# Attention and LSTM group loops of a graph-transformer layer written out group by group

## The chip, the cores and the metric

The kernel runs on one core of a Trainium2 chip. The metric is device time in microseconds for one execution, taken as the median of several runs. TensorE is called PE here, VectorE DVE, ScalarE ACT, GpSimd POOL; SP is the engine that issues the plain DMAs.

## What is computed

The input is x (6250 nodes of 256 features) and 106,250 edges (source, destination), sorted by destination. The layer adds three branches:

```python
xn = _layernorm(x)
# gnn: sum of neighbours, two products, one LSTM step
agg = jax.ops.segment_sum(xn[src], dst, num_segments=N)
h = jax.nn.relu(agg @ W_rel + b_rel + xn @ W_root)
i, f, g, o = jnp.split(h @ W_ih.T + b_ih + b_hh, 4, axis=-1)
gnn = (jax.nn.sigmoid(o) * jnp.tanh(jax.nn.sigmoid(i) * jnp.tanh(g))) @ W_fc + b_fc
# mix: linear attention with 8 heads, two layer norms, an MLP of 1024
q_phi, k_phi = _phi(xn @ Wq + bq), _phi(xn @ Wk + bk)
out = (q_phi @ kv) * z            # kv, z: sums of k_phi over all nodes
y = _layernorm(xn + out @ Wo + bo, ln1_g, ln1_b)
mix = _layernorm(y + jax.nn.relu(y @ W1 + b1) @ W2 + b2, ln2_g, ln2_b)
x = x + gnn + mix
# ffn: a mixture of two of eight experts, one routing for all nodes
x = x + ffn(_layernorm(x))
```

Products are in float32; the LSTM and expert weights are split in a high and a low float32r part, which makes three products of one.

## The kernel before

Five stages follow each other, each a block with one instruction stream per engine and a barrier at its end: front_phase (layer norm, a transposed copy of xn, keys, the attention sums), mix_phase (attention and MLP), rest_phase (LSTM weights), gnn_phase (the LSTM branch), and the two expert stages. The change touches mix_phase and gnn_phase.

**Groups.** Both work on groups of GN = 500 nodes, four tiles of SUB = 125. There are GROUPS = 12 whole groups and one of TAIL = 2 tiles. On ACT, DVE and PE the first group is written out, `body(0, GS, first=True)`, groups 1 to 11 are a loop of the engine (`Fori`, 11 passes), and the short last group is written out again. POOL has a loop of 14 passes in mix_phase and one of 12 in gnn_phase, SP one of 10 and one of 11. In an engine's loop g is a register. Every address with g in it (`bass.ds(g * GN, GN)`) and every wait value with g in it (`PRE + g * NP + s + 1`) is computed by instructions of the engine's own sequencer; PRE = 16 keeps these values positive.

**Edges.** The sum over neighbours runs beside both stages. POOL gathers rows of the table of xn by indirect DMA (line 665 in mix_phase, line 1291 in gnn_phase) into a ring of RING = 4 slots, 4 gathers of 128 rows each for one slot; the indices are copied to `stage` every four slots (lines 654, 1279). DVE builds a one-hot matrix of destinations (`one_hot`, lines 803, 1369), PE multiplies rows by it into psG (`sum_edges`, lines 977, 1520), and DVE adds the result to a window of accT (`add_window`, lines 820, 1386). The start of the window is data: `load_bases` (line 810) reads four bases into registers of DVE. Eight such sums belong to a group.

**Order in mix_phase.** `mix_order` is one list of steps which all engines walk through. For group g the steps on which the prediction speaks are, in the order of PE: t0 (four transposes of ya into psX, line 1011), an edge sum, t1 (the same for the other two tiles, which waits until ACT has saved t0 as x1T, line 732), then w1 products (line 1018, wait for x1T) mixed with the queries of group g + 1 (line 946), the divisors (line 953) and edge sums, then the two attention products "wo" of group g + 1 (line 963), then the w2 products (line 1030). These write the same banks psN and so wait for DVE's ya sum of the attention product (`attention_sum`, line 840). On DVE, after ACT's second pair of exponentials (lines 685, 686), stand qphi (827), the output steps of the group before (797, 798), one-hots and window adds, two reciprocals with their multiplies (832, 834), the residuals (901, 902), the output steps again and then line 840.

**Order in gnn_phase.** `order` is its list. For each of four column blocks PE computes three gates (line 1560, 12 products each), with an edge sum after 8 of the 12 gates; then the hidden layer of group g + 1 (lines 1530, 1533) and the last product (line 1572). Each edge sum waits for its gathered rows; a ring slot is gathered anew when its sum is done.

Of the kernel before, what the change touches and what calls it, by code (L numbers as in the profile page):

```python
# [51 lines left out]
GROUPS = N // GN  # L52
# [503 lines left out]
def mix_phase(nc, io, sb, psum, sem, slot_taken, stats_taken, gathered, xnT, accT, ident, src_t, dst_rel, base_i, iota_w,  # L556
# [7 lines left out]
    with ExitStack() as ctx:  # L564
# [57 lines left out]
        def _(sp):  # L622
            def load(g, ns):

                sp.wait_ge(wo_saved, PRE + g * NP)
                sp.dma_start(xng[:, 0:ns, :], xn_dram[bass.ds(g * GN, ns * SUB), :].rearrange("(j p) d -> p j d", p=SUB)
                             ).then_inc(xn_in, 16)

            def store(g, ns):
                sp.wait_ge(s1_ready, PRE + g * NP + ns // 2)  # L630
                sp.dma_start(s1_dram[bass.ds(g * GN, ns * SUB), :].rearrange("(j p) d -> p j d", p=SUB),
                             yb[:, 0:ns, :]).then_inc(s1_out, 16)
                sp.wait_ge(s1_out, g * 16 + 16)
                sp.sem_inc(s1_stored, 1)
# [4 lines left out]
            load(1, GS)  # L639
            with sp.Fori(1, GROUPS - 1) as g:  # L640
                load(g + 1, GS)
                store(g - 1, GS)
# [6 lines left out]
        def _(pool):  # L649
# [19 lines left out]

            with pool.Fori(0, GROUPS + 2) as g:  # L670
                body(g)

        @block.scalar
        def _(act):
# [74 lines left out]
            body(0, GS, first=True)  # L749
            with act.Fori(1, GROUPS) as g:  # L750
                body(g, GS)
# [5 lines left out]
        def _(dve):  # L757
# [164 lines left out]
            body(0, GS, first=True)  # L922
            with dve.Fori(1, GROUPS) as g:
                body(g, GS)
# [10 lines left out]
        def _(pe):  # L935
# [101 lines left out]
            body(0, GS, first=True)  # L1037
            with pe.Fori(1, GROUPS) as g:
                body(g, GS)
# [117 lines left out]
def gnn_phase(nc, io, sb, psum, sem, slot_taken, stats_taken, gathered, accT, ident, zsum, z_mv, src_t, dst_rel, base_i, iota_w,  # L1157
# [8 lines left out]
    with ExitStack() as ctx:  # L1166
# [79 lines left out]
        def _(sp):  # L1246
# [20 lines left out]
            load_x(0, GN)  # L1267
            with sp.Fori(0, GROUPS - 1) as g:
                body(g, GS, GN)
# [4 lines left out]
        def _(pool):  # L1274
# [20 lines left out]

            with pool.Fori(0, GROUPS) as g:
                body(g)

        @block.scalar
        def _(act):  # L1300
# [44 lines left out]
            body(0, GS, first=True)  # L1345
            with act.Fori(1, GROUPS) as g:
                body(g, GS)
# [5 lines left out]
        def _(dve):  # L1353
# [138 lines left out]
            body(0, GS, first=True)  # L1492
            with dve.Fori(1, GROUPS) as g:
                body(g, GS)
# [9 lines left out]
        def _(pe):  # L1504
# [75 lines left out]
            body(0, GS, first=True)  # L1580
            with pe.Fori(1, GROUPS) as g:
                body(g, GS)
# [399 lines left out]
```

## Time and profile before

| | us |
|---|---|
| median of 3 runs | 1871.78 |
| lowest and highest of them | 1869.13, 1876.97 |
| the profiled execution | 1881.77 |
| its span, first to last instruction | 1880.0 |
| PE busy | 1658.5 (88%) |
| DVE busy | 1076.0 (57%) |
| POOL busy | 1048.1 (56%) |
| ACT busy | 621.4 (33%) |

The profile is one execution, ten microseconds longer than the median. Busy time counts compute and gather instructions; register, branch and semaphore instructions are not in it. The attention loop runs from about 255 to 748 us of the span, the LSTM loop from about 887 to 1517.

### The profile page before, as it was taken

To read this page: it belongs to the slowest core of one execution; us is meant where nothing else is said; L and a number is where in the kernel's file an instruction comes from. 1 tells how busy PE (TensorE), PEld (TensorE's weight loads), DVE (VectorE), ACT (ScalarE), POOL (GpSimd) and SP (SyncE) were. 2 spreads that over 40 slices of the span, in tenths; PEclk is the share of its full clock that TensorE was granted. 3 is DMA by queue.
4 is the path that set the end of the run, shared out by engine and by line. 5 is a ranking of instruction groups with operands and counts; after the bars stand their busy time and mean duration, and the time that the engine had idled before them with its cause. 6 is when DMAs were issued, how large, how long until landed. Compare 5 with 4: busy or idle time off the path is not lost. (4 is left out here: it accounts for less than half of the span.)

```text
span 1880.0 us, 31832 instructions
## 1 busy us (share of the span) xinstructions
PE 1658.5 (88%) x9842; PEld 1251.0 (67%) x9842; DVE 1076.0 (57%) x2749; ACT 621.4 (33%) x1131; POOL 1048.1 (56%) x1062
## 2 busy tenths in 40 slices
PE   5883699999999999469999999999999974999996
PEld 4771466666666666347777777787777763888885
DVE  7764466666666666333343443343443343899998
ACT  3540233333333333132322222322223223544453
POOL 3234777777776777355665555655556302566553
PEclk9996799999999999779999999999999996999998
DMA  6653334444444433352443333433334202011111
GB/s 211 234 177 115 112 110 117 119 119 122 119 120 116 124 116 106 99 182 82 122 122 108 93 109 99 133 111 103 102 100 116 83 28 78 22 44 44 48 47 47
DMA packets 113531, 200.11 MB, mean 106 GB/s; under 512 B 15594, under 2 KB 82000, under 8 KB 113232
## 3 DMA queue, kind: packets, MB, share of 16 engines
q0 software_dynamic: 39936, 109.11, 20.4%
q1 hardware_dynamic: 73551, 90.47, 14.8%
q8 instruction: 22, 0.36, 0.1%
q14 instruction: 22, 0.17, 0.0%
HBM read 160.62 MB, written 38.89 MB: 106 GB/s over the span
## 5 line engine op out<-in xcount | busy, mean ns | idle before, releaser
L1291 POOL DMA_INDIRECT g_ring<-table_dram,g_stage x384 | 384.1, 1000 | 283.8 <-PE psG L1520 165.6
L665 POOL DMA_INDIRECT ring<-table_dram,stage x448 | 438.8, 980 | 166.1 <-issue 126.0
L1560 PE MATMUL psF<-h_split,w_ih 128*128 128x500 f32 (+1 forms) x1872 | 437.4, 386 | 2.0 <-DVE h_split L1403 2.0
L1560 PEld LDWEIGHTS psF<-h_split,w_ih 128*128 128x128 f32 x1872 | 334.2, 188 | 62.1 <-DVE h_split L1403 2.5
L1783 POOL TENSOR_TENSOR hg_split<-hg,hg_split 128x500 fp32r<-128x500 f32 (+1 forms) x104 | 145.2, 1406 | 124.4 <-ACT hg_split L1811 113.2
L1018 PE MATMUL psF<-x1T,w 128*128 128x500 f32 (+1 forms) x416 | 188.5, 587 | 14.8 <-ACT x1T L732 14.8
L1030 PE MATMUL psN<-w,ffh 128*125 128x256 f32 x800 | 184.2, 386 | 14.0 <-DVE ya L840 14.0
L1030 PEld LDWEIGHTS psN<-w,ffh 128*125 128x125 f32 x800 | 148.9, 190 | 39.3 <-issue 18.1
L1896 PE MATMUL psF<-z_split,e 128*128 128x500 f32 (+1 forms) x624 | 149.3, 385 | 15.9 <-DVE z_split L1826 15.9
L1907 PE MATMUL psN<-e,hg_split 128*125 128x512 f32 x400 | 145.4, 401 | 5.3 <-POOL hg_split L1783 4.1
L1386 DVE TENSOR_TENSOR accT<-accT,psG 128x80 f32 x96 | 22.9, 239 | 213.6 <-PE psG L1520 193.2
L1018 PEld LDWEIGHTS psF<-x1T,w 128*128 128x128 f32 x416 | 78.5, 194 | 96.5 <-issue 88.5
L1896 PEld LDWEIGHTS psF<-z_split,e 128*128 128x128 f32 x624 | 112.0, 191 | 37.1 <-issue 16.0
L1530 PE MATMUL psF<-xT_tile,w_root 128*128 128x500 f32 x208 | 97.4, 591 | 34.7 <-DMA xT_tile<-xT_dram 34.7
L977 PEld LDWEIGHTS psG<-oh,ring 128*128 128x128 f16 x1792 | 61.9, 97 | 78.8 <-issue 64.2
L1909 PE MATMUL psN<-e,hg_split 128*125 128x256 f32 x400 | 112.5, 281 | 0.0
L1403 DVE TENSOR_TENSOR h_split<-hx,h_split 128x500 fp32r<-128x500 f32 x52 | 35.9, 691 | 121.3 <-ACT h_split L1320 121.3
L742 ACT ACTIVATE ffh<-psF,colb 128x500 f32<-128x500 f32 (+1 forms) x104 | 68.7, 661 | 107.2 <-PE psF L1018 106.3
L1533 PE MATMUL psF<-acc_split,w_rel 128*128 128x500 f32 x312 | 99.7, 455 | 0.0
L1334 ACT ACTIVATE gi<-psF,gnn_cols 128x500 f32<-128x500 f32 (+1 forms) x52 | 34.5, 663 | 185.6 <-PE psF L1560 185.6
L1810 ACT ACTIVATE hg<-psF,e1b 128x500 f32<-128x500 f32 (+1 forms) x104 | 69.0, 663 | 79.4 <-PE psF L1896 64.1
L977 PE MATMUL psG<-oh,ring 128*128 128x40 f16 x1792 | 63.7, 181 | 34.4 <-DMA ring<-table_dram,stage 28.1
(190 smaller groups left out, 2647.0 us busy)
## 6 DMA issues: line engine op xcount, KB each, us to landing
ring<-table_dram,stage POOLq DMA_INDIRECT x448
xin<-in_x SPq DMA_DIRECT2D x7, 896.0 KB, 6.0
xn_dram<-xnb SPq DMA_DIRECT2D x7, 896.0 KB, 7.7
table_dram<-xhl SPq DMA_DIRECT2D x7, 896.0 KB, 8.2
xT_dram<-xnT SPq DMA_DIRECT2D x7, 896.0 KB, 10.0
g_ring<-table_dram,g_stage POOLq DMA_INDIRECT x384
xng<-xn_dram SPq DMA_DIRECT2D x12, 500.0 KB
s_dram<-yb SPq DMA_DIRECT2D x12, 500.0 KB
```

The lines of the kernel that those rows point to most:

```text
L665: pool.indirect_dma_start(out=ring[:, r, c, :], out_offset=None, in_=io["table_dram"][:, :], in_offset=bass.IndirectOffsetOnAxis(ap=stage[ ...
L977: last = nc.tensor.matmul(psG[:, s % 2, k * W:(k + 1) * W], ring[:, s % RING, c, cut:cut + P], oh[:, s % OH, c, :], start=(c + part == 0), ...
L1018: last = nc.tensor.matmul(psF[:, bank, 0:n], w1[:, k, s * P:(s + 1) * P], x1T[:, k, 0:n], start=(k == 0), stop=(k == K2 - 1))
L1030: last = nc.tensor.matmul(psN[0:SUB, p, s % 2, :], ffh[:, k, s * SUB:(s + 1) * SUB], w2[:, k, :], start=(k == 0), stop=(k == FF // P - 1))
L1291: pool.indirect_dma_start(out=ring[:, r, c, :], out_offset=None, in_=io["table_dram"][:, :], in_offset=bass.IndirectOffsetOnAxis(ap=stage[ ...
L1530: nc.tensor.matmul(psF[:, m % F, 0:GN], w_root[:, k, m * P:(m + 1) * P], xT[:, k, :], start=(k == 0), stop=False)
L1533: last = nc.tensor.matmul(psF[:, m % F, 0:GN], w_rel[:, wp, k, m * P:(m + 1) * P], acc_s[:, xp, k, :], start=False, stop=(k == K2 - 1 and ...
L1560: last = nc.tensor.matmul(psF[:, pos % F, 0:n], w_ih[:, wp, k, x * DH + m * P:x * DH + (m + 1) * P], h_s[:, xp, k, 0:n], start=(k == 0 and ...
L1783: pool.tensor_tensor(h_s[:, 1, m, 0:n], hx[:, m % 2, 0:n], h_s[:, 0, m, 0:n].bitcast(F32), ALU.subtract).then_inc(h_low, 1)
L1896: last = nc.tensor.matmul(psF[:, m % F, 0:n], e1[:, wp, m // HM, k, (m % HM) * P:(m % HM + 1) * P], z_s[:, half, xp, k, 0:n], start=(k == ...
L1907: nc.tensor.matmul(psN[0:SUB, j, :], h_s[:, 0, m, j * SUB:(j + 1) * SUB], e2[:, m, :, :].rearrange("p t d -> p (t d)"), start=(m == 0), st ...
L1909: last = nc.tensor.matmul(psN[0:SUB, j, 0:D], h_s[:, 1, m, j * SUB:(j + 1) * SUB], e2[:, m, 0, :], start=False, stop=(m == TILES - 1))
```

## The change

Nine loops become Python loops, so that the program contains each group's instructions with numbers in place of registers: SP, POOL, ACT, DVE and PE in mix_phase (SP 10 passes, POOL 14, the others 11), and the same five in gnn_phase (SP 11, POOL 12, the others 11). The bodies, their order, the waits and the tiles stay. The loops of front, rest and expert stages are not touched.

```diff
@@ mix_phase: sync, gpsimd, scalar, vector, tensor
-            with sp.Fori(1, GROUPS - 1) as g:
+            for g in range(1, GROUPS - 1):
                 load(g + 1, GS)
                 store(g - 1, GS)
...
-            with pool.Fori(0, GROUPS + 2) as g:
+            for g in range(0, GROUPS + 2):
                 body(g)
...
-            with act.Fori(1, GROUPS) as g:
+            for g in range(1, GROUPS):
                 body(g, GS)
...
-            with dve.Fori(1, GROUPS) as g:
+            for g in range(1, GROUPS):
                 body(g, GS)
...
-            with pe.Fori(1, GROUPS) as g:
+            for g in range(1, GROUPS):
                 body(g, GS)
@@ gnn_phase: sync, gpsimd; scalar, vector and tensor as above
-            with sp.Fori(0, GROUPS - 1) as g:
+            for g in range(0, GROUPS - 1):
                 body(g, GS, GN)
...
-            with pool.Fori(0, GROUPS) as g:
+            for g in range(0, GROUPS):
                 body(g)
```

On PE near the start of a looped attention group, from the first edge sum over the second transposes to the first w1 product (ISA is a sequencer instruction: a register setting or a wait that stands alone), before:

```order
L968 ISA
L970 REGISTER_ALU [waits oh_ready]
L972 ISA [waits ag_added]
L977 MATMUL psG<-oh,ring 128x40 [waits gathered0]
L977 MATMUL psG<-oh,ring 128x40 x15
L1007 REGISTER_ALU
L1011 MATMUL psX<-ident,ya 128x125 [waits x1T_ready,x1_ready]
L1011 MATMUL psX<-ident,ya 128x125 x3
L1016 ISA [waits x1T_ready]
L1018 MATMUL psF<-x1T,w 128x500 [waits f_saved]
```

and the same steps in the changed kernel:

```order
L977 MATMUL psG<-oh,ring 128x40 [waits gathered0,ag_added,oh_ready]
L977 MATMUL psG<-oh,ring 128x40 x15
L1011 MATMUL psX<-ident,ya 128x125 [waits x1T_ready,x1_ready]
L1011 MATMUL psX<-ident,ya 128x125 x3
L1018 MATMUL psF<-x1T,w 128x500 [waits f_saved,x1T_ready]
```

The register work and the separate waits are gone; the waits stand with the product that needs them.

On DVE, at the second load of window bases in an attention group, between the first and the second reciprocal, before:

```order
L803 ISA [waits ag_ready]
L803 TENSOR_TENSOR oh<-dst_rel,iota_w 128x160
L810 REGISTER_ALU
L810 TENSOR_LOAD base_i
L810 ISA x8
L816 REGISTER_ALU
L820 ISA [waits ag_added,ag_ready]
L820 TENSOR_TENSOR accT<-accT,psG 128x2x40
L831 REGISTER_ALU
L832 RECIPROCAL ea<-eb 128x500 [waits f_saved]
```

and in the changed kernel:

```order
L803 TENSOR_TENSOR oh<-dst_rel,iota_w 128x160 [waits ag_ready]
L810 TENSOR_LOAD base_i
L810 ISA x8
L820 ISA [waits ag_added,ag_ready]
L820 TENSOR_TENSOR accT<-accT,psG 128x2x40
L832 RECIPROCAL ea<-eb 128x500 [waits f_saved]
```

The load and the window address computed from it stay, since they are data; the arithmetic on g goes.

On ACT, at the start of a looped attention group, where the transposes are saved, before:

```order
L750 UNCONDITIONAL_BRANCH
L750 ISA
L730 ISA [waits x_t]
L732 ACTIVATE x1T<-psX,colb 128x250 [waits f_ready]
L732 ACTIVATE x1T<-psX,colb 128x250
L728 REGISTER_ALU
L732 ACTIVATE x1T<-psX,colb 128x250 [waits f_ready,x_t]
```

and in the changed kernel:

```order
L732 ACTIVATE x1T<-psX,colb 128x250 [waits f_ready,x_t]
L732 ACTIVATE x1T<-psX,colb 128x250
L732 ACTIVATE x1T<-psX,colb 128x250 [waits f_ready,x_t]
L732 ACTIVATE x1T<-psX,colb 128x250
L742 ACTIVATE ffh<-psF,colb 128x500 [waits w2_ready,f_ready]
```

Both waits now stand at the first activation.

## Rows read from the trace of the kernel before

**Rows 1.** The page's busy times: us, share of the span, instructions.

```profile
PE 1658.5 (88%) x9842; PEld 1251.0 (67%) x9842; DVE 1076.0 (57%) x2749; ACT 621.4 (33%) x1131; POOL 1048.1 (56%) x1062
```

**Rows 2.** Busy times by stretch: attention loop, first LSTM group, LSTM loop; columns named.

```profile
core 0: us, PE busy (x) PEld busy (x) DVE busy (x) ACT busy (x) POOL busy (x), PEclk, DMA share, GB/s
300.00:700.00 400.00, 370.01 (x2317) 245.96 (x2316) 271.09 (x702) 135.21 (x234) 289.61 (x309) 1.00 0.41 118
833.76:889.47 55.71, 55.71 (x345) 43.12 (x345) 17.88 (x42) 15.17 (x24) 32.03 (x34) 1.00 0.34 99
887.00:1510.00 623.00, 615.57 (x3841) 476.97 (x3840) 247.18 (x666) 178.38 (x306) 340.95 (x356) 1.00 0.36 107
```

**Rows 3.** Timeline, PE, attention loop: start, us, instruction, count [idle before, releaser].

```profile
614.97 0.59 PE L1011 MATMUL psX<-ident,ya 125*128 125x125 f32 x4
615.40 0.56 PE L977 MATMUL psG<-oh,ring 128*128 128x40 f16 x16
616.84 0.62 PE L1011 MATMUL psX<-ident,ya 125*128 125x125 f32 x4 [0.88 <-ACT x1T L732]
618.64 1.94 PE L1018 MATMUL psF<-x1T,w 128*128 128x500 f32 x4 [1.18 <-ACT x1T L732]
...
644.63 3.69 PE L1030 MATMUL psN<-w,ffh 128*125 128x256 f32 x16 [1.27 <-DVE ya L840]
...
659.48 0.59 PE L1011 MATMUL psX<-ident,ya 125*128 125x125 f32 x4
```

**Rows 4.** What PE's edge sums of line 1520 waited for: us, times.

```profile
  DMA g_ring<-table_dram,g_stage: 7.4, 11
```

**Rows 5.** Timeline, ACT, the same attention group.

```profile
615.68 1.01 ACT L732 ACTIVATE x1T<-psX,colb 128x250 f32<-128x250 f32 x2 [5.97 <-PE psX L1011]
617.50 1.01 ACT L732 ACTIVATE x1T<-psX,colb 128x250 f32<-128x250 f32 x2 [0.80 <-PE psX L1011]
```

**Rows 6.** Timeline, PE and ACT, start of the last, written-out attention group.

```profile
748.49 0.59 PE L1011 MATMUL psX<-ident,ya 125*128 125x125 f32 x4
...
749.12 1.01 ACT L732 ACTIVATE x1T<-psX,colb 128x250 f32<-128x250 f32 x2 [5.94 <-PE psX L1011]
...
750.19 0.48 PE L1018 MATMUL psF<-x1T,w 128*128 128x250 f32 x1 [0.71 <-ACT x1T L732]
```

**Rows 7.** Timeline, DVE, attention loop, the chain to line 840.

```profile
627.76 0.68 DVE L827 SCALAR_TENSOR_TENSOR qphi<-ea,eb 128x500 f32<-128x500 f32 x1 [2.92 <-ACT eb L686]
...
633.97 0.32 DVE L803 TENSOR_TENSOR oh<-dst_rel,iota_w 128x160 f16<-128x160 f32 x1
635.37 0.24 DVE L820 TENSOR_TENSOR accT<-accT,psG 128x80 f32 x1 [1.08 <-issue]
635.52 3.27 DVE L832 RECIPROCAL ea<-eb 128x500 f32<-128x500 f32 x1
...
643.80 0.68 DVE L840 TENSOR_TENSOR ya<-psN,xng 125x512 f32<-125x512 f32 x1
```

**Rows 8.** Timeline, DVE, first, written-out attention group, the same load of bases.

```profile
230.85 0.32 DVE L803 TENSOR_TENSOR oh<-dst_rel,iota_w 128x160 f16<-128x160 f32 x1
231.94 0.24 DVE L820 TENSOR_TENSOR accT<-accT,psG 128x80 f32 x1 [0.77 <-issue]
```

**Rows 9.** Timeline, POOL: gathers and copies of indices, attention loop, then LSTM loop.

```profile
353.94 0.21 POOL L654 COPY stage<-src_t 128x16 int32 x1
...
397.13 0.21 POOL L654 COPY stage<-src_t 128x16 int32 x1
...
620.68 0.95 POOL L665 DMA_INDIRECT ring<-table_dram,stage  x1 [0.30 <-issue]
...
1008.16 0.95 POOL L1291 DMA_INDIRECT g_ring<-table_dram,g_stage  x1 [2.02 <-issue]
```

**Rows 10.** Timeline, PE, first attention group.

```profile
236.83 0.55 PE L977 MATMUL psG<-oh,ring 128*128 128x40 f16 x16 [0.35 <-DMA ring<-table_dram,stage]
```

**Rows 11.** DMA queue q8, 310 to 770, then 830 to 890: packets, MB, share.

```profile
q8 instruction: 1, 0.02, 0.0%
q8 instruction: 3, 0.05, 0.3%
```

More of the change, by code:

```diff
@@ L1345, in _ @@
             body(0, GS, first=True)
-            with act.Fori(1, GROUPS) as g:
+            for g in range(1, GROUPS):
                 body(g, GS)
@@ L1492, in _ @@
             body(0, GS, first=True)
-            with dve.Fori(1, GROUPS) as g:
+            for g in range(1, GROUPS):
                 body(g, GS)
@@ L1580, in _ @@
             body(0, GS, first=True)
-            with pe.Fori(1, GROUPS) as g:
+            for g in range(1, GROUPS):
                 body(g, GS)
```

## The prediction

> **What bounds the kernel now.** I began with the page's busy shares: TensorE (PE) leads with 88%, and no other engine is over 57% [rows 1]. The change touches only the attention stage and the LSTM stage, so next came the table of stretches. In the middle of the attention loop PE is busy 370.0 of 400.0 us, in the LSTM loop 615.6 of 623.0, both at a granted clock of 1.00, which is the 2.4 GHz level [rows 2]. Both loops are PE loops. An edit on another engine is worth what it takes out of a PE wait and no more.
>
> The timeline of PE then gives the waits of one attention group [rows 3]. The first transpose starts at 614.97 and that of the next group at 659.48, so a group takes 44.51 us. In it PE waits three times: 0.88 us before the second transposes and 1.18 before the first w1 product, both for ScalarE's x1T, and 1.27 before the first w2 product, for VectorE's ya. That is 3.33 us a group, 36.6 us in the 11 passes of the loop: all that the attention loop can give. In the LSTM loop PE waits only for gathered rows, 7.4 us in 11 waits [rows 4]. The rest of the 1880 us is not in loops that change. The question is how much of 36.6 + 7.4 us is register work.
>
> **What the change removes, by row.** The kernel contains both forms already: the first and the last group of each stage are written out, the middle ones loop. So most prices come from comparing like places.
>
> *ScalarE's wait for the transposes.* In the loop the instruction that waits for x_t is followed by another with the second wait; written out, both waits sit at the activation. First transpose start to ACT start: 614.97 to 615.68 in the loop, 0.71 us; 748.49 to 749.12 in the last group, 0.63 us [rows 5, 6]. Gain 0.08. For the second pair the loop shows only 0.04 us from the end of the transposes (616.84 + 0.62) to ACT at 617.50, so nothing is left to gain.
>
> *PE's wait for x1T.* ACT start to the next PE start: 1.16 (615.68 to 616.84) and 1.14 us (617.50 to 618.64) in the loop, 1.07 (749.12 to 750.19) written out [rows 3, 5, 6]. Gain 0.09 and 0.07. These with the first are 0.24 us a group, all on the path, since PE is stopped.
>
> *VectorE's chain to ya.* The third PE wait ends with the add on line 840. I followed VectorE back from it: the chain starts at 627.76, when ScalarE's second exponential pair is there, and runs to 644.48 without a wait, but for one hole of 1.08 us before the window add at 635.37 [rows 7]. There the kernel loads the next four window bases into registers; the load stays, but the address and wait arithmetic around it goes. One-hot start to add start: 633.97 to 635.37 in the loop, 1.40 us; 230.85 to 231.94 in the written-out first group, 1.09 us [rows 7, 8]. Gain 0.31. Elsewhere in the chain no row carries idle time, the last one at 643.80 neither, though there are register additions all along it: the sequencer works them off while the engine is busy.
>
> *PE's wait for ya.* Line 840 starts at 643.80 and PE at 644.63, 0.83 us later [rows 3, 7], with two register additions between the waits. No written-out group stops here, so I bound it: not below 0.00 gain, since two instructions go, and not above the 0.15 us between the add's end at 644.48 and PE's start. I take 0.08, what the other PE wait gave. After these savings PE still waits, so nothing else is late in their place: 0.80, 1.02 and 0.88 us remain of the three.
>
> *The way back of the loop on PE.* The first transposes after it, at 614.97 and 659.48, carry no idle time [rows 3]. What covers it is the work that PE still has queued from the group before. Nothing is booked; uncovered it would be at most a few additions of the kind priced above, 0.1 us a group. The Trainium skill ("Advanced Engine Details and Errata", Control Flow Timing) puts a compare-and-branch at about 108 ns; by it the 22 ways back of PE would give 2.4 us more.
>
> *POOL, SP.* Their loops go too. Gathers keep their pace: 0.95 us and 0.30 between them, fixed by the gather instruction [rows 9]. Register additions stand only between the four gathers of one ring slot and the next, and around the index copy, twice a group. SP's transfers in these stages are not what PE waits for.
>
> Sum for one attention group: 0.08 + 0.09 + 0.07 + 0.31 + 0.08 = 0.63 us, and 6.9 us for 11.
>
> **What is given back.** POOL needs 43.19 us for the gathers of one group (353.94 to 397.13) [rows 9], PE 44.51. With PE at 43.88 PE is still the slower one. But the stage starts with the ring empty, and shortly before the loop, at 236.83, PE still waits 0.35 us for gathered rows [rows 10]. From there POOL gains 44.51 - 43.19 = 1.32 us a group on PE now; in the changed kernel 0.69. I book the savings of the first looped group up to its own tight place (0.24 us) and all of the next (0.63) as lost to the gathers: 0.9 us back.
>
> **LSTM loop.** Written out, PE needs 55.71 us from 833.76 to 889.47 and is busy all of it [rows 2]; and looped groups are busy 615.6 of 623.0, where the 7.4 us missing are just the gather wait [rows 2, 4]. Register work on PE, ScalarE and VectorE is thus hidden here. What can move is the gather wait of 7.4 us. Its chain is PE's first edge sum, then 16 gathers at 1.25 us, then the landing. Only POOL's first reaction and the copy have register work. Bounds: 0 and 7.4 us; I take 0.5, nearest to the row of unchanged pace.
>
> **Sum.** 6.9 - 0.9 + 0.5 = 6.5 us. The profiled execution took 1881.8 us, so 1875.3 for it. The median of the runs shown is 1871.8, ten less; the waits are a property of the program, so I carry the difference over: **1865.3 us**, 0.35% less.
>
> **What the change adds: code.** Some 10 more groups of each stage must be brought in as instructions. The rows on DMA show it [rows 11]: from 310 to 770 us, over ten passes of the attention loop, queue q8 brought one packet of 16 KB; from 830 to 890 us, one written-out LSTM group, it brought three. So the loops run without new code, and the written-out form needs 3 packets per LSTM group. An attention group has 2317 / 400 x 44.51 = 258 matmuls against 345 in the LSTM stretch [rows 2], so about 2: some 50 more in all. The 0.3% share of 16 engines in 60 us is 2.9 us for three packets, 0.96 us each. Cover: PE is busy 55.71 of 55.71 us in a stretch in which such packets arrived [rows 2, 11]. If the cover holds, the cost is zero, as booked. The Trainium skill ("Runtime: NRT & Kernel Launch", Instruction fetch mechanics) says that the next page is fetched while the current one runs, mostly hidden, and that a taken branch can leave that window and stall; by this rule too the longer code is free here.
>
> **Rivals.**
> 1. *The gather wait shrinks as well.* If POOL's registers cost as much as those around VectorE's load (0.3 to 0.4 us) on each LSTM group, most of the 11 waits shrink, up to the whole 7.4. For: 7.4 us in 11 waits is 0.7 us each, so a small shift ends most of them. Against: POOL's fixed pace. With 4 to 7.4 us more, 1858 to 1861. A variant comes from the same section of the skill: a back-edge that leaves the window would cost a fetch. As a mechanism here it would be 22 passes x 0.96 us = 21 us, so 1851; the single packet in ten passes speaks against it. Chance 0.17 for both, of it 0.02 for the variant.
> 2. *The time comes back.* PE stays tied to the gathers for more groups than two, or VectorE's hole is set by the base load in the later groups as well. Then the three small terms stay, 11 x 0.24 = 2.6 us, less up to 0.9: about 1870. For: POOL has only 0.69 us a group in hand once PE is at 43.88, and now and then POOL pauses for 2.02 us between two gathers [rows 9]. Chance 0.16.
> 3. *Slower: code arrives late.* Each page that isn't there when the one before ends stops PE. Wholly uncovered, 50 x 0.96 = 48 us, 1913. It turns the gain into a loss from 6.5 / 50 = 0.13 us a page, and into one of 0.5% (9.4 us) from 0.32 us a page. For: in the loops gathers take the same DMA engines (pages and gathers meet 50 times instead of a few). Against: the zero idle time of the row above, with gathers running. Chance 0.12; where late, I expect 1882 to 1895.
>
> **How the numbers follow.** Forecast 0.55, rivals 0.17, 0.16, 0.12. The runs before lie from 1869.1 to 1877.0, so a measurement tells about 0.5%, 9.4 us, from no change; the forecast's gain is under that, but the spread carries it over in one case of five: 0.11. Faster 0.17 + 0.11 = 0.28; same 0.44 + 0.16 = 0.60; slower 0.12. The range takes in rivals 1 and 2 and the bounds of the sum, 1857 to 1875; late code is left out.
>
> **What would show it.** In the profile after: PE waits of about 0.80, 1.02 and 0.88 us in each attention group, a group of 43.9 us; VectorE's hole near 0.77; more packets on q8 in both stages, 2 to 3 per group, with no PE idle beside them; an LSTM group within 0.1 us of before. I am wrong if PE idles with no releaser near a packet, if the third wait stays at 1.27, or if the gather wait changes by more than 2 us in all.

## Result: 7 us less, and the profile after

| | before | changed |
|---|---|---|
| median, 18 runs each, us | 1875.81 | 1868.71 |
| lowest and highest | 1869.13, 1880.68 | 1865.17, 1872.93 |
| the profiled execution, its span | 1881.77, 1880.0 | 1871.02, 1869.2 |

The ratio is 0.9962, 95% interval 0.9951 to 0.9973: the change takes 5 to 9 us. The page of the changed kernel, first its busy times as in [rows 1], then two of its DMA queues:

```profile
PE 1650.9 (88%) x9842; PEld 1244.9 (67%) x9842; DVE 1071.3 (57%) x2748; ACT 621.9 (33%) x1131; POOL 1057.4 (57%) x1062
...
q8 instruction: 71, 1.16, 0.3%
q14 instruction: 53, 0.43, 0.1%
```

Before, the whole execution had 22 packets on q8 and 22 on q14. The work is the same, the shares too. What moved is in the timeline of PE, here the whole attention group that answers to [rows 3] and the start of the group after it:

```profile
607.59 0.59 PE L1011 MATMUL psX<-ident,ya 125*128 125x125 f32 x4
608.02 0.56 PE L977 MATMUL psG<-oh,ring 128*128 128x40 f16 x16
609.38 0.62 PE L1011 MATMUL psX<-ident,ya 125*128 125x125 f32 x4 [0.80 <-ACT x1T L732]
611.09 1.95 PE L1018 MATMUL psF<-x1T,w 128*128 128x500 f32 x4 [1.10 <-ACT x1T L732]
...
636.79 3.69 PE L1030 MATMUL psN<-w,ffh 128*125 128x256 f32 x16 [1.10 <-DVE ya L840]
...
653.43 0.62 PE L1011 MATMUL psX<-ident,ya 125*128 125x125 f32 x4 [0.80 <-ACT x1T L732]
```

From 609.38 to 653.43 a group takes 44.05 us, where it took 44.51; 44.06 is the usual figure. The waits are 0.80, 1.10 and 1.10 for 0.88, 1.18 and 1.27. ScalarE in the same group, to be held against [rows 5]:

```profile
608.22 1.01 ACT L732 ACTIVATE x1T<-psX,colb 128x250 f32<-128x250 f32 x2 [6.14 <-PE psX L1011]
610.03 1.01 ACT L732 ACTIVATE x1T<-psX,colb 128x250 f32<-128x250 f32 x2 [0.80 <-PE psX L1011]
```

And VectorE's chain to line 840, to be held against [rows 7]:

```profile
620.23 0.68 DVE L827 SCALAR_TENSOR_TENSOR qphi<-ea,eb 128x500 f32<-128x500 f32 x1 [3.07 <-ACT eb L686]
...
626.49 0.31 DVE L803 TENSOR_TENSOR oh<-dst_rel,iota_w 128x160 f16<-128x160 f32 x1
627.53 0.24 DVE L820 TENSOR_TENSOR accT<-accT,psG 128x80 f32 x1 [0.73 <-issue]
...
635.96 0.68 DVE L840 TENSOR_TENSOR ya<-psN,xng 125x512 f32<-125x512 f32 x1
```

The chain takes 15.73 us (620.23 to 635.96) for 16.04, and the hole before the add is 0.73 for 1.08.

**Where the 10.8 us between the two spans are.** The first query product of the attention stage starts at 160.01 before and 157.62 after: 2.4 us lie ahead of anything that was changed. From there to the first product of the LSTM stage it is 654.26 and 645.21 us, 9.05 less. The rest of the span is 0.6 longer. Of the 9.05, 5.0 are the shorter waits of 11 groups (11 x 0.45). 1.7 come from one group fewer with a slow first w1 product, on which more below. 2.7 are the tail, from the start of the last, short group to the first product of the LSTM stage (65.78 and 63.08 us), in which PE waits for gathered rows in both. The groups ahead of the loop give 0.3 back. The 5.0 are shown to belong to the program, group by group. For the tail this is open, but likely: it takes 64.3 to 65.8 us in the four profiles of this study that keep POOL's attention loop with the old order (before, LSTM stage alone, and the two parts by engine below), and 61.4 to 63.4 in the three that write the whole attention stage out and change nothing else in it. The medians differ by 7.1; 5.0 alone lies at the edge of the interval (0.9973 is 5.1 us), 5.0 and some 2 for the tail in its middle.

The two loops in the table of stretches, as in [rows 2]:

```profile
300.00:700.00 400.00, 372.12 (x2342) 247.72 (x2343) 271.00 (x709) 136.22 (x236) 296.75 (x313) 1.00 0.42 120
887.00:1510.00 623.00, 615.48 (x3814) 477.78 (x3812) 242.03 (x656) 177.94 (x306) 337.43 (x350) 1.00 0.36 105
```

The LSTM loop has not moved: 615.5 us busy of 623, and what its edge sums wait for is as in [rows 4]:

```profile
  DMA g_ring<-table_dram,g_stage: 7.5, 12
```

### The profile page after: what moved, and what is told of

It is laid out like the page before. It is cut to its first block and busy times, and to the rows that moved or that the text cites. A ratio compares the mean times of both kernels' runs of the same rounds, so it can differ in the third digit from the quotient of the medians.

```text
span 1869.2 us, 28724 instructions
## 1 busy us (share of the span) xinstructions
PE 1650.9 (88%) x9842; PEld 1244.9 (67%) x9842; DVE 1071.3 (57%) x2748; ACT 621.9 (33%) x1131; POOL 1057.4 (57%) x1062
## 3 DMA queue, kind: packets, MB, share of 16 engines
q8 instruction: 71, 1.16, 0.3%
## 5 line engine op out<-in xcount | busy, mean ns | idle before, releaser
L665 POOL DMA_INDIRECT ring<-table_dram,stage x448 | 444.3, 992 | 155.2 <-issue 129.6
L1783 POOL TENSOR_TENSOR hg_split<-hg,hg_split 128x500 fp32r<-128x500 f32 (+1 forms) x104 | 145.6, 1410 | 123.3 <-ACT hg_split L1811 111.8
L1896 PE MATMUL psF<-z_split,e 128*128 128x500 f32 (+1 forms) x624 | 149.9, 387 | 17.3 <-DVE z_split L1826 17.3
L1907 PE MATMUL psN<-e,hg_split 128*125 128x512 f32 x400 | 144.6, 399 | 4.8 <-POOL hg_split L1783 3.5
L1896 PEld LDWEIGHTS psF<-z_split,e 128*128 128x128 f32 x624 | 112.6, 192 | 38.7 <-issue 17.4
L977 PEld LDWEIGHTS psG<-oh,ring 128*128 128x128 f16 x1792 | 61.4, 97 | 79.9 <-issue 63.3
L1810 ACT ACTIVATE hg<-psF,e1b 128x500 f32<-128x500 f32 (+1 forms) x104 | 69.0, 663 | 78.7 <-PE psF L1896 62.9
```

The source lines that it names most:

```text
L665: pool.indirect_dma_start(out=ring[:, r, c, :], out_offset=None, in_=io["table_dram"][:, :], in_offset=bass.IndirectOffsetOnAxis(ap=stage[ ...
L977: last = nc.tensor.matmul(psG[:, s % 2, k * W:(k + 1) * W], ring[:, s % RING, c, cut:cut + P], oh[:, s % OH, c, :], start=(c + part == 0), ...
L1783: pool.tensor_tensor(h_s[:, 1, m, 0:n], hx[:, m % 2, 0:n], h_s[:, 0, m, 0:n].bitcast(F32), ALU.subtract).then_inc(h_low, 1)
L1896: last = nc.tensor.matmul(psF[:, m % F, 0:n], e1[:, wp, m // HM, k, (m % HM) * P:(m % HM + 1) * P], z_s[:, half, xp, k, 0:n], start=(k == ...
L1907: nc.tensor.matmul(psN[0:SUB, j, :], h_s[:, 0, m, j * SUB:(j + 1) * SUB], e2[:, m, :, :].rearrange("p t d -> p (t d)"), start=(m == 0), st ...
```

## Experiments

Each kernel was compared with the kernel before on the same chip; ratios are to it. All but the two marked "loops" start from the changed kernel or from a part of its change.

### The change in parts: which stage, which engine

Four kernels write out only some of the loops of the two stages. There are ten of them, five in each stage; the count of nine ahead of the prediction is one short.

```diff
@@ attention stage only: the five loops of mix_phase
-            with pe.Fori(1, GROUPS) as g:
+            for g in range(1, GROUPS):
@@ LSTM stage only: the five loops of gnn_phase, the same edit
@@ ScalarE and TensorE of the attention stage only
@@ VectorE of the attention stage only, the same edit
```

> Only the five attention loops are written out; the LSTM loops stay. Theory A (the gain is made of single places in the attention group): nearly all of the gain stays, 0.45 us in each of 11 groups and what the shorter tail adds, 5 to 7.5 us less than before; PE waits of 0.80, 1.10 and 1.10 us. Theory B (looping as such costs a little everywhere, on every way back and every register instruction): the gain splits by groups, so about half of it, 3 to 4 us. In the LSTM loop the trace should be that of before in both theories except that B sees groups longer than 57.1 us by a few tenths.

> Only the five LSTM loops are written out. Theory A: no change, within 1.5 us of before; the gather wait stays at 7 to 8 us in 11 or 12 waits, some 30 more packets on q8 and no PE idle beside them. Theory B: 3 to 4 us less. If late code costs something that the attention half hides, this kernel is slower than before, by 0.1 us a packet or more, 3 us or more.

> Only the attention loops of ScalarE and TensorE are written out; VectorE, POOL and SP keep theirs, and so does the whole LSTM stage. Theory: the terms of ScalarE's and TensorE's registers come alone, 0.08 before the second transposes and 0.08 before the first w1 product; the third wait stays at 1.27 and VectorE's hole at 1.08. Group 44.35, 11 x 0.16 = 1.8 us less than before, ratio 0.999. Rival (the 0.11 us ahead of the third wait is TensorE's own register work): the wait ahead of the wo products goes here already and the group falls by up to 0.27, 3.0 us.

> Only VectorE's attention loop is written out. Theory: VectorE's hole at the load of bases falls from 1.08 to 0.73 and its chain to ya by 0.31, TensorE's third wait by as much; the waits for x1T stay at 0.88 and 1.18. Group 44.20, 11 x 0.31 = 3.4 us less than before, ratio 0.998. With the ScalarE and TensorE part alone it adds up to the whole attention part (0.9973, 5.0 us). Rival (the two parts overlap or one needs the other): their sum is off by over 2 us, or the third wait stays.

| written out | median, us | ratio, 95% interval | waits of a group | group, us |
|---|---|---|---|---|
| attention stage | 1869.51 | 0.9973 (0.9963 to 0.9983) | 0.80, 1.10, 1.08 | 44.05 |
| LSTM stage | 1877.45 | 1.0011 (1.0002 to 1.0021) | 0.88, 1.18, 1.27 | 44.50 |
| ScalarE, TensorE | 1871.55 | 0.9984 (0.9968 to 1.0000) | 0.80, 1.10, 1.34 | 44.35 |
| VectorE | 1870.42 | 0.9980 (0.9966 to 0.9994) | 0.88, 1.18, 1.08 | 44.20 |

The timelines of PE show it to the hundredth. ScalarE and TensorE alone:

```profile
432.04 0.62 PE L1011 MATMUL psX<-ident,ya 125*128 125x125 f32 x4 [0.80 <-ACT x1T L732]
...
433.76 1.94 PE L1018 MATMUL psF<-x1T,w 128*128 128x500 f32 x4 [1.10 <-ACT x1T L732]
...
459.75 3.69 PE L1030 MATMUL psN<-w,ffh 128*125 128x256 f32 x16 [1.34 <-DVE ya L840]
...
476.40 0.62 PE L1011 MATMUL psX<-ident,ya 125*128 125x125 f32 x4 [0.80 <-ACT x1T L732]
```

VectorE alone:

```profile
435.16 0.62 PE L1011 MATMUL psX<-ident,ya 125*128 125x125 f32 x4 [0.88 <-ACT x1T L732]
...
436.96 1.94 PE L1018 MATMUL psF<-x1T,w 128*128 128x500 f32 x4 [1.18 <-ACT x1T L732]
...
462.64 3.69 PE L1030 MATMUL psN<-w,ffh 128*125 128x256 f32 x16 [1.08 <-DVE ya L840]
...
479.36 0.62 PE L1011 MATMUL psX<-ident,ya 125*128 125x125 f32 x4 [0.88 <-ACT x1T L732]
```

The first group is 44.36 us, the second 44.20: 0.15 and 0.31 under 44.51, together 0.46 of the 0.45 that the whole attention part gives. In the group the parts add up, and nothing is left over for POOL and SP; what POOL's loop may be worth lies in the tail (above). In the first kernel the third wait grew from 1.27 to 1.34: by the waits the group should have lost 0.16 - 0.07 = 0.09, by its period it lost 0.15. So a wait's length does not tell what an edit gives; the group's period does.

The LSTM stage alone gives nothing or costs a little. Its gather wait in this profile was 10.0 us in 10 waits; in the other profiles of this study it was 5.1 to 8.5. The 2 us of its median are of that size. That writing out causes it is not shown, since the changed kernel, with the same LSTM code, has 7.5.

### The cost of the load of bases on the path

```diff
@@ attention body on VectorE: one load of eight bases, off the chain to line 840
-                        if s % HALF == 0:
-                            bases = load_bases(g * SGI + SGI + s, HALF)
-                        add_window(g * SGI + SGI + s, (s - LAG) % 2, bases[s % HALF])
+                        if s == 0:
+                            bases = load_bases(g * SGI + SGI, SGI)
+                        add_window(g * SGI + SGI + s, (s - LAG) % 2, bases[s])
@@ or, in another kernel: the load inside the chain done twice
+                        if s == HALF:
+                            bases = load_bases(g * SGI + SGI + s, HALF)
```

> The changed kernel, and all eight window bases of an attention group are loaded at its first window add, so the second load (the hole of 0.73 us in VectorE's chain to the ya sum) is gone; the load at the group's start reads twice as many. If the chain on VectorE alone sets PE's third wait, that wait falls from 1.10 to 0.35 us or so and a group from 44.06 to 43.3: 8 us less than the changed kernel, 15 less than before. If POOL's gathers are the next bound (about 43.1 us a group, plus slow ones), PE begins to wait for gathered rows and only 2 to 5 us more are gained. If the load at the group's start is on the path as well, nothing is gained.

> The changed kernel with the second load of bases of each attention group made twice in a row, which nothing needs: the disputed cost, doubled. If VectorE's chain sets PE's third wait, the hole grows from 0.73 to 1.6 to 1.9 us, the wait from 1.10 to 2.0 to 2.3 and a group to 45 to 45.2: 10 to 13 us more than the changed kernel, 3 to 6 more than before. If the load has slack, the time stays at that of the changed kernel.

One load of eight: 1873.91 us, ratio 0.9994 (0.9982 to 1.0006). Double load: 1896.51 us, ratio 1.0117 (1.0101 to 1.0132). The double load makes the hole 2.26 us; PE, in the timeline of one group of that kernel (its lines are two further down), waits in a new place:

```profile
393.17 0.62 PE L1013 MATMUL psX<-ident,ya 125*128 125x125 f32 x4 [0.80 <-ACT x1T L732]
...
417.00 3.72 PE L965 MATMUL psN<-kvwo,qphi 128*125 128x256 f32 x16 [1.05 <-DVE qphi L834]
...
422.06 3.69 PE L1032 MATMUL psN<-w,ffh 128*125 128x256 f32 x16 [1.34 <-DVE ya L840]
...
438.70 0.62 PE L1013 MATMUL psX<-ident,ya 125*128 125x125 f32 x4 [0.80 <-ACT x1T L732]
```

45.53 us a group, 1.48 over the changed kernel for 1.53 us more of hole: this hole is on the path almost one for one. I had expected a hole of 1.6 to 1.9 us and 10 to 13 us more than the changed kernel; it is 28. Of them 16 are the 11 groups at 1.48, and 7 are four more groups with a slow first w1 product (see below); the rest I have not taken apart.

With the load moved off the chain, the third wait falls from 1.10 to 0.31 and a group is 43.27 us (432.58 to 475.85), as the chain says. Yet the kernel gains nothing. PE in this kernel, from one group to the start of the third:

```profile
387.62 0.62 PE L1011 MATMUL psX<-ident,ya 125*128 125x125 f32 x4 [0.80 <-ACT x1T L732]
...
389.34 3.49 PE L1018 MATMUL psF<-x1T,w 128*128 128x500 f32 x4 [1.10 <-ACT x1T L732]
...
415.94 3.69 PE L1030 MATMUL psN<-w,ffh 128*125 128x256 f32 x16 [0.31 <-DVE ya L840]
...
432.58 0.62 PE L1011 MATMUL psX<-ident,ya 125*128 125x125 f32 x4 [0.80 <-ACT x1T L732]
...
434.30 1.94 PE L1018 MATMUL psF<-x1T,w 128*128 128x500 f32 x4 [1.10 <-ACT x1T L732]
...
475.85 0.62 PE L1011 MATMUL psX<-ident,ya 125*128 125x125 f32 x4 [0.80 <-ACT x1T L732]
```

The same four products take 3.49 us at 389.34 and 1.94 at 434.30. The first group lasts 44.96 us, the second 43.27. The table of stretches of the same kernel, 5 us each, columns as in [rows 2] with the granted clock third from the end, tells why:

```profile
385.00:390.00 5.00, 3.10 (x30) 2.26 (x29) 1.78 (x4) 2.02 (x4) 3.79 (x4) 0.96 0.43 126
390.00:395.00 5.00, 5.00 (x10) 2.18 (x9) 3.23 (x20) 0.98 (x2) 3.45 (x5) 0.70 0.29 80
430.00:435.00 5.00, 3.10 (x31) 2.39 (x30) 1.76 (x4) 2.02 (x4) 3.78 (x5) 1.00 0.44 125
435.00:440.00 5.00, 5.00 (x28) 2.39 (x28) 3.56 (x21) 2.28 (x4) 3.27 (x6) 1.00 0.33 93
```

After the two waits for x1T PE ran part of the time at the lower level, 1.2 GHz. Seven of the 11 groups of this profile are like that, six more than in the changed kernel, at about 1.7 us each: 10.2 us, more than the 11 x 0.79 = 8.7 that the edit brings. The loop takes 487.84 us (252.63 to 740.47) for 486.26 (253.49 to 739.75). The tail is 4.4 us longer as well, which I have not explained. The slow groups are not an accident of one profile: the granted clock, averaged over a whole execution, is 0.946 to 0.951 in all 12 executions of this kernel and 0.951 to 0.956 in the 18 of the changed kernel. Why a shorter third wait brings more of them stays open.

### The order: taking the waits away instead of the register work

```diff
@@ mix_order: the two query products of the next group go to the front
-    plan = """t0 E ln20 t1 ln21 w10 q0 w11 E norm20 norm21 qphi0 q1 w12 E qphi1 ...
+    plan = """t0 q0 E ln20 t1 q1 ln21 w10 w11 E norm20 norm21 qphi0 w12 E qphi1 ...
```

Two kernels have this edit: one written out, one with the loops of before.

> The changed kernel with one edit of the list that sets the order: the two query products of the next group move to the front, q0 behind the first transposes and q1 behind the second ones (before they stood behind the second w1 product and behind the second edge sum after it). They need nothing of the group, so they lie where TensorE waits for x1T (0.80 and 1.10 us), and VectorE's chain to ya, which begins with their exponentials, starts some 5 us earlier, so that the third wait (1.10) goes too. Theory (TensorE's three waits are all that the attention loop can give, and behind them the gathers are next): no wait for x1T and none for ya stays; TensorE alone would need 44.06 - 3.00 = 41.06 us a group, but POOL needs 43.1 to 43.2 for a group's gathers, so the group settles at 43.2 and some 2 us of gather waits a group appear. 11 x 0.86 = 9.5 us less than the changed kernel: about 1859, ratio to before 0.991. The slow first products behind the x1T waits (groups of 45.7 us with a granted clock under 1.00) go too if it was the pause ahead of them that brought them; if it was not, they show up elsewhere, 1 to 7 times at 1.7 us. Rival (ScalarE becomes late: it now does the exponentials of q0 ahead of the second x1T): a wait for x1T of over 0.5 us before the first w1 product, group above 43.6, gain under 5 us.

> The kernel before, all ten loops kept, with the same one edit of the order. Theory (register work costs only what a wait of TensorE shows): with the three waits gone the loops cost nothing, TensorE's own group (41.2) is under POOL's 43.2 in both forms, so this kernel equals the written-out one with the same order within 2 us: about 1860, ratio to before 0.992; in the attention loop groups of 43.2 us. Rival (register work of a loop costs something of its own, whatever is waited for): it stays 4 to 6 us above the written-out one, as before and after stand to each other.

Written out: 1862.41 us, ratio 0.9936 (0.9912 to 0.9960). With loops: 1868.49 us, ratio 0.9967 (0.9953 to 0.9981). PE's waits for x1T are gone from every looped group; in two profiled groups of the written-out one its waits are:

```profile
406.86 0.55 PE L977 MATMUL psG<-oh,ring 128*128 128x40 f16 x16 [0.94 <-DMA ring<-table_dram,stage]
...
416.47 0.55 PE L977 MATMUL psG<-oh,ring 128*128 128x40 f16 x16 [2.06 <-DMA ring<-table_dram,stage]
...
454.39 3.69 PE L1030 MATMUL psN<-w,ffh 128*125 128x256 f32 x16 [0.31 <-DVE ya L840]
```

I had expected 1859 to 1860 for both. The gathers have become the bound: 43.05 us a group over nine groups written out, 43.30 with loops. The first gather of the stage starts at 158.9 in one and 159.0 in the other, the last at 758.4 and 762.5: 4.1 us, most of the 6 between the medians. So here the rival was nearer than my theory. Of the 4.1 us, 1.4 are POOL's own register work: behind each of the 28 index copies it idles 0.86 us in the loop form and 0.81 written out. Another 2.3 are its waits for PE, 8.9 us for 6.6. The remaining 0.4 us and the slower tail I have not taken apart.

### The gathers: the index copy off POOL's path

```diff
@@ POOL, attention stage: copy the next half's indices before the last slot of this one
+            copy(0, 0)
             def body(g, last=False):
                 for a in range(2):
-                    pool.wait_ge(ag_ready, PRE + g * SGI + (a + 1) * HALF - SGI)
-                    pool.tensor_copy(stage[:, a, :], src_t[...]).then_inc(staged, 1)
                     pool.wait_ge(staged, g * 2 + a + 1)
                     for h in range(HALF):
                         ...
                         pool.wait_ge(ag_ready, PRE + g * SGI + s + 1 - RING)
+                        if h == HALF - 1 and not (last and a == 1):
+                            copy(g, a + 1)
...
-            for g in range(0, GROUPS + 2):
+            for g in range(0, GROUPS + 1):
                 body(g)
+            body(GROUPS + 1, last=True)
```

> The written-out kernel with the queries first, and one edit on POOL in the attention stage: the index copy of the next half group is issued before the last four gathers of the running one, so that the gather behind the copy no longer waits for it (0.81 us idle, 28 times). Theory (in the queries-first kernels the gathers set the group, 43.05 us written out from 298.19 to 685.60): POOL's group falls by 1.6 to 41.4 and TensorE's own group becomes the bound, 41.44 us as from 342.33 to 383.77, with the wait for ya of 0.78 in every group and no gather waits inside the loop. 11 x 1.5 = 16 us less there, and 3 to 6 us more from the gather-bound first groups and the tail: 1840 to 1844, ratio to before 0.983. Rival (the gathers' pace is set by the transfers and not by POOL's own time): the group stays above 42.5 and the time above 1855.

> Both edits (queries first, index copy early) in the kernel before, with all loops kept. Theory (a group's period is the longest of the engines' own, and register work is charged where that engine idles): TensorE's group 41.94 us as in the looped queries-first kernel from 343.91 to 385.85, with a wait for ya of 1.16 us. 11 x 0.45 = 5 us above the written-out one: about 1846, ratio 0.986. Rival (with POOL no longer the bound the loops cost as much as they did in the queries-first pair, 6 us, in the tail and not in the groups): groups equal within 0.2 us and the difference outside the loop.

> The changed kernel with only the index copy on POOL moved early; the order of the steps stays. Theory (the attention loop of the changed kernel is TensorE's with its three waits, the gathers stand 0.9 us behind it): its groups stay at 44.06 us and POOL waits longer for free slots. Only the gather-bound ends of the stage shrink: the start by 4 x 0.8 = 3 us, the tail by 2 to 3. About 5 us under the changed kernel, ratio to before 0.994. Rival (gathers already set part of the loop): groups under 44.0, gain over 8 us.

| | median, us | ratio, 95% interval | group, us |
|---|---|---|---|
| both edits, written out | **1839.24** | 0.9813 (0.9794 to 0.9833) | 41.43 |
| both edits, loops | 1848.95 | 0.9859 (0.9844 to 0.9873) | 41.95 |
| copy early alone, written out | 1868.68 | 0.9964 (0.9952 to 0.9977) | 44.06 |

PE in the first of them, the waits of one group (lines are four further down):

```profile
354.02 0.55 PE L981 MATMUL psG<-oh,ring 128*128 128x40 f16 x16 [0.42 <-DMA ring<-table_dram,stage]
...
358.32 3.69 PE L1034 MATMUL psN<-w,ffh 128*125 128x256 f32 x16 [0.20 <-issue]
```

And in the second, one group:

```profile
450.12 3.69 PE L1034 MATMUL psN<-w,ffh 128*125 128x256 f32 x16 [1.16 <-DVE ya L844]
...
492.07 3.69 PE L1034 MATMUL psN<-w,ffh 128*125 128x256 f32 x16 [1.17 <-DVE ya L844]
```

Of 3.00 us of waits in a group of the changed kernel 0.6 are left written out. Gathers, ya and PE are within half a microsecond of each other there; I had expected the gather waits to vanish and the one for ya to stay at 0.78. With loops ten of the 11 groups no longer meet the gathers, but VectorE's chain: 1.16 us of wait and 0.52 more a group, 5.2 in ten. That is the register work of the change again, on another order. The first looped group is another matter: 46.17 us for 41.44, with gather waits of 1.08 and 2.79 us and a granted clock of 0.76 behind them. So the 11 groups are 9.8 us longer (465.63 us for 455.80). The medians differ by 9.7, the spans by 9.2, since two things outside the loop nearly cancel: 2.2 us are there before the stage starts and 2.7 come behind it, and the tail is 5.5 shorter (64.88 us for 70.35; written out, PE runs at a granted clock of 0.50 to 0.76 from 715 to 730). So 5.2 us are shown to be register work, and no more.

The copy alone gives nothing: groups of 44.06 and the time of the changed kernel (1868.71). I had expected 5 us from the ends of the stage; its profile shows 2.1 from the first query product to the first LSTM product (156.10 to 799.24, 643.14 us for 645.21), and the medians none. POOL's 0.81 is worth 1.6 a group behind the new order and nothing ahead of it.

### More code: the expert stage written out too

```diff
@@ the expert stage of the changed kernel: SP, POOL, ACT, DVE, and PE as here
-            with pe.Fori(0, TURNS) as turn:
+            for turn in range(0, TURNS):
```

> The changed kernel with the loops of the expert stage written out as well (SP, POOL, ScalarE, VectorE, TensorE), so still more code. Theory (code is brought in beside the work and a loop costs only where an engine waits on register work): more packets of 16 KB on the instruction queues in the last 350 us, no idle time of TensorE beside them; that stage has few waits ended by register work, so the time is that of the changed kernel within 2 us, ratio to before 0.996. Rival (the added code is not free, as the LSTM stage alone written out, at 1.0011, might say): slower than the changed kernel by 2 us or more.

1863.87 us, ratio 0.9933 (0.9920 to 0.9945): 5 under the changed kernel, where I had expected no difference. The instruction queues bring 10 and 6 packets from 1600 to 1840 us for 1 and 1, and PE is not late: it is busy 240.0 of the 240 us, in the changed kernel 238.8. The group's period is 22.43 us with the loops against 22.07 written out (1683.10 to 1705.53 and 1632.97 to 1655.04), 4.3 us in 12 groups. The place shows in the timelines, where PE's products of the hidden layer (L1896) end and those of the output (L1907) begin; the latter need ACT's activation (L1810, L1811) of the first hidden tile and then POOL's subtraction (L1783). Changed kernel:

```profile
1683.10 5.62 PE L1896 MATMUL psF<-z_split,e 128*128 128x500 f32 x24
1684.80 1.28 ACT L1810 ACT_TABLE_LOAD   x1 [5.86 <-PE psF L1896]
1686.10 0.68 ACT L1810 ACTIVATE hg<-psF,e1b 128x500 f32<-128x500 f32 x1
1687.42 1.27 POOL L1783 TENSOR_TENSOR hg_split<-hg,hg_split 128x500 fp32r<-128x500 f32 x1 [4.25 <-ACT hg_split L1811]
1688.83 0.49 PE L1907 MATMUL psN<-e,hg_split 128*125 128x512 f32 x1
```

Experts written out:

```profile
1632.97 5.62 PE L1896 MATMUL psF<-z_split,e 128*128 128x500 f32 x24
1634.53 0.68 ACT L1810 ACTIVATE hg<-psF,e1b 128x500 f32<-128x500 f32 x1 [5.72 <-PE psF L1896]
1635.86 1.27 POOL L1783 TENSOR_TENSOR hg_split<-hg,hg_split 128x500 fp32r<-128x500 f32 x1 [3.74 <-ACT hg_split L1811]
1638.42 0.39 PE L1907 MATMUL psN<-e,hg_split 128*125 128x512 f32 x1
```

5.73 us from PE row to PE row in the loop, 5.45 written out. The loop form has a row that the other lacks: ACT_TABLE_LOAD, 1.28 us, ahead of the first activation of a group. It stands in each of the 12 passes of ACT's loop, and written out once in the whole stage. With it the chain PE, ACT, POOL, PE sets the time, and its pieces add up: 1.70 us to the table load, 1.30 to the activation, 1.32 to POOL, 1.27 for the subtraction, which ends at 1688.69, and 0.14 to PE at 1688.83, together 5.73. Written out, POOL is done at 1637.13, 1.29 us before PE gets there. So what the loop costs here is in the main a load repeated in each pass, and not register work of PE; no run writes out ACT's loop alone, so this is read from the rows and not shown by an edit. It also means that this kernel does not test more code by itself: a gain came along with it. The attention and LSTM stages have no such load in their loops, in either form. And it shows how little the busy row tells: of 0.36 us a group, PE's idle time showed 0.11.

## Why the prediction was right, and where its steps missed

I gave 1865.3 us, 6.5 less than before, by the likeliest case. Measured were 7.1 less, at a median of 1868.71 where that of before was 1875.81; the runs of before had been 4 us lower at first. By the interval the sum is right, but that it came so close is in part luck, as its steps show:

- **The bound, three waits of PE.** Right. The parts alone change exactly these waits, and the order edit that removes two of them removes them from the group.
- **ScalarE's wait for x_t, 0.08.** Right: 607.59 to 608.22 is 0.63.
- **PE's waits for x1T, 0.09 and 0.07.** The second is right (610.03 to 611.09 is 1.06, gain 0.08). The first missed: 608.22 to 609.38 is still 1.16. I priced it by the last group's first w1 product, but the transposes carry the same two waits in both forms, so there was nothing to remove. The order listing in this document shows it. The waits I forecast, 0.80 and 1.02, were 0.80 and 1.10; the 0.80 came from the 0.08 ahead of it, not from its own term.
- **VectorE's hole, 0.31.** Right in size: chain 16.04 to 15.73, hole 0.73 for my 0.77. VectorE alone gives 0.31 a group.
- **PE's wait for ya, 0.08.** Missed: 635.96 to 636.79 is 0.83, as before. So the two register additions cost nothing there; I read this as work done while PE waited. It was the term with no row of its own, and its lower bound, zero, was the truth.
- **Group 43.9 us.** It is 44.06. The sum was 0.63 a group where 0.45 came, 6.9 where 5.0 came.
- **0.9 us back to the gathers.** Missed, with the other sign: the two first looped groups take 44.06 and 44.08. I carried the gather wait at 236.83 of before over to the changed kernel, which has none there. The one sign of a short delay is 0.30 us at 322.01, for a one-hot matrix and not for gathered rows, and the wait after it is 0.44 shorter.
- **LSTM 0.5.** Missed small: 7.4 to 7.5 us, zero. Zero was the lower bound.
- **Code at no cost.** Right, and the count too: 49 more packets on q8 for my 50. I had not counted the 31 more on q14. No PE idle time stands beside them. The Trainium skill ("Runtime: NRT & Kernel Launch", Instruction fetch mechanics) has the next page fetched while the current one runs; the trace agrees.
- **The way back of the loop, nothing.** Right: writing out ScalarE and TensorE takes 0.15 us off a group, and the two waits account for 0.16. The price of some 108 ns that the Trainium skill gives a compare-and-branch ("Advanced Engine Details and Errata", Control Flow Timing), 1.2 us for PE's 11 ways back in this stage, does not show in the period of a PE that has work queued.

So the sum of the terms was 6.5, and what the groups really save is 5.0. The other 2 us of the measured 7.1 are not in the prediction at all: in the two profiles they are the tail (2.7) and one slow product (1.7), neither of which I had considered. An overestimate in the groups and an omission outside them nearly cancelled. Rival 2, about 1870, is near the median, but its mechanism (PE tied to the gathers, or the hole unchanged) did not happen. Rival 1 (the gather wait stayed at 7.5 us), its variant and rival 3 did not happen either.

A reason that proved less than I made of it: "busy all of it, so register work is hidden". For the LSTM loop it came out, since PE's period stayed (868.44 to 925.73 after, 57.29, for 879.84 to 937.07, 57.23). But the expert stage, where PE is busy 238.8 of 240 us, had 0.36 us a group to give, so a busy row alone is no proof that a loop costs nothing.

## What to carry to other kernels

Writing a loop out pays where an engine stands idle and then has register work ahead of its next instruction, on the chain that sets the period: here 0.08 us at a wait and 0.31 at a load of addresses, and nothing at most other places. Compare periods of a group in both forms, since waits and busy shares each mislead, and look for rows that only one form has: the expert stage gained from a table load of 1.28 us that left the loop, which has nothing to do with registers. Before removing the register work at a wait, ask whether independent work can fill the wait: with all loops kept, moving two products and one copy took off 27 us, and writing the ten loops out in the old order 7.

## What the runs showed of the hardware that was not expected

**The granted clock after short waits.** In the attention loop the first w1 product (four instructions, 1.94 us) sometimes lasts 2.7 to 3.6 us. Changed kernel, the one place of 11:

```profile
565.00:570.00 5.00, 4.57 (x7) 2.08 (x8) 3.19 (x20) 1.05 (x2) 3.27 (x6) 0.66 0.30 80
570.00:575.00 5.00, 5.00 (x28) 2.48 (x27) 1.13 (x3) 3.88 (x8) 2.90 (x4) 1.00 0.29 80
```

The clock went down to the 1.2 GHz level and came back within 5 us, and the group is 1.6 us longer (561.92 to 607.59, 45.67). Ahead of it PE had waited 0.80 and 1.10 us within 4 us, as in every other group. The number of such groups in one profile each was: before 2, changed 1, attention stage alone 3, LSTM stage alone 1, ScalarE and TensorE alone 0, VectorE alone 2, one load 7, double load 5, copy early 1, experts too 1. In the changed kernel, with the copy early and with the experts too it was the same group of the 11, the eighth, and with one load the slow groups follow a pattern, 1, 3, 4, 6, 7, 9 and 10 of the 11. That speaks against mere chance, but what sets it is open. In the queries-first kernels the waits for x1T are gone and so are slow first products, but the lower clock shows up behind gather waits instead: written out in two groups, behind 2.61 and 1.81 us, with loops in one, behind 2.05 us. A difference of 2 us between kernels with these waits may be one such group.

**Loads of bases.** Four bases in VectorE's chain cost a hole of 0.73 us with constant addresses and 1.08 with computed ones, and the same load twice 2.26. The load at a group's start, off the path, makes a hole of mostly 1.36 us for four bases and of 2.64 to 3.06 for eight, about twice as much.
